# Digits of the one-hot and the normalisations' means and deviations in PSUM; the records by target loaded and filed by GpSimd beside the first ranking

### Which function is being tuned?

```python
def _layernorm(x, axis=-1, eps=1e-05):
    m = jnp.mean(x, axis=axis, keepdims=True)
    v = jnp.var(x, axis=axis, keepdims=True)
    return (x - m) / jnp.sqrt(v + eps)
...
    edge_index = jnp.stack([src, dst])
    h = jnp.maximum(_layernorm(x, axis=-1), 0.0)
    x = x + _L0_gnn_ref(h, edge_index, L0_gnn_W1, L0_gnn_b1, L0_gnn_W2, L0_gnn_b2)
    h = jnp.maximum(_layernorm(x, axis=-1), 0.0)
    x = x + _L1_gnn_ref(h, src, dst, edge_attr_8, ...)
    h = jnp.maximum(_layernorm(x, axis=-1), 0.0)
    x = x + _L2_gnn_ref(h, edge_index, edge_weight, L2_gnn_W0, L2_gnn_b0, L2_gnn_W1, L2_gnn_b1)
    h = jnp.maximum(_layernorm(x, axis=-1), 0.0)
    x = x + _L3_gnn_ref(h, edge_index, edge_attr_2, L3_gnn_W1, L3_gnn_root1, L3_gnn_bias1, L3_gnn_W2, L3_gnn_root2, L3_gnn_bias2)
```

### What does the change do?

`load_records` becomes a helper that works inside a block that it is given, with the engine that clears and files given too. The records by source are loaded as before, by VectorE, ahead of everything. The records by target are loaded inside the first ranking's block, with GpSimd clearing and filing. The 256 digits that the one-hot is compared with are copied to an f32 tile in PSUM, once in each ranking. The mean and the reciprocal deviation of the normalisations lie in PSUM in `att_rows` (both of its normalisations), in the pass over all nodes (`slots`), in `prop_init` and in `slot_pass`; in `pair_rows` and in `prop_steps` they stay in SBUF.

```diff
-def load_records(k, keys, others, attrs, rec):
-
-    nc = k.nc
+def load_records(k, st, block, fill, keys, others, attrs, rec):
+
+
     k.phase("load")
...
+    @fill
+    def _(eng):
+        eng.memset(flat[:, 0:T], NO_KEY).then_inc(cleared, 1)
+        eng.memset(flat[:, T:words * T], 0).then_inc(cleared, 1)
+        eng.memset(rec[:, :, :], 0).then_inc(cleared, 1)
+
+        eng.wait_ge(cleared, 3)
+        eng.wait_ge(landed, 32 * len(parts))
+        at = w0 = 0
+        for _, w in parts:
+            src = flat[:, at:at + w * T].rearrange("p (t w) -> p t w", w=w)
+            eng.tensor_copy(rec[:, :, w0:w0 + w], src).then_inc(filed, 1)
+            at, w0 = at + w * T, w0 + w
+        eng.wait_ge(filed, len(parts))
...
@@ sort_step
+            digits = k.pb("digits", [P, DIG], F32, st)
             ps_cnt = k.pb("ps_cnt", [P, 512], F32, st)
...
             ch = Chain(dve, dve_done)
+            ch.link(dve.tensor_copy(digits[:, :], k.digits[:, :]))
...
                     dig[:, c * HOT:(c + 1) * HOT].rearrange("p (t o) -> p t o", o=1).to_broadcast([P, HOT, DIG]),
-                    k.digits[:, :].rearrange("p (o d) -> p o d", o=1).to_broadcast([P, HOT, DIG]),
+                    digits[:, :].rearrange("p (o d) -> p o d", o=1).to_broadcast([P, HOT, DIG]),
                     ALU.is_equal).then_inc(hot_made, 1)
...
-def ln_buffers(k, st, tag, n):
-
-    b = {x: k.sb(f"{tag}_{x}", [P, n], F32, st) for x in ("sum", "mean", "ssq", "var", "sd", "rstd")}
+def ln_buffers(k, st, tag, n, spread_in=None):
+
+    b = {x: k.sb(f"{tag}_{x}", [P, n], F32, st) for x in ("sum", "ssq", "var", "sd")}
+    if spread_in is None:
+        b |= {x: k.sb(f"{tag}_{x}", [P, n], F32, st) for x in ("mean", "rstd")}
+    else:
+        b |= {"mean": spread_in[:, 0, 0:n], "rstd": spread_in[:, 1, 0:n]}
...
@@ att_rows
-        ln1, ln2 = ln_buffers(k, st, "ln1", G2), ln_buffers(k, st, "ln2", G2)
+        ps_ln = k.pb("ps_ln", [P, 4, G2], F32, st)
+        ln1, ln2 = ln_buffers(k, st, "ln1", G2, ps_ln[:, 0:2, :]), ln_buffers(k, st, "ln2", G2, ps_ln[:, 2:4, :])
...
@@ NormNodes (slots)
-        self.ln = ln_buffers(k, st, "ln", J)
+        self.ln = ln_buffers(k, st, "ln", J, k.pb("ps_ln", [P, 2, J], F32, st))
...
@@ Perceptron (slot_pass has depth 2, prop_steps depth 1)
-        self.ln = ln_buffers(k, st, "mln", n)
+        self.ln = ln_buffers(k, st, "mln", n, k.pb("ps_ln", [P, 2, n], F32, st) if depth > 1 else None)
...
@@ prop_init
-        ln = ln_buffers(k, st, "ln", CH)
+        ln = ln_buffers(k, st, "ln", CH, k.pb("ps_ln", [P, 2, CH], F32, st))
...
@@ gnn_kernel
-            load_records(k, a[s], a[d], [(a["edge_weight"].bitcast(I32).rearrange("(e w) -> e w", w=1), 1)], rec[s])
-            load_records(k, a[d], a[s], [(a["edge_attr_2"].bitcast(I32), 2), (a["edge_attr_8"].bitcast(I32), 8)],
-                         rec[d])
-            sort_step(k, (rec[s], place[s], 0, None))
+            weights = [(a["edge_weight"].bitcast(I32).rearrange("(e w) -> e w", w=1), 1)]
+            attrs = [(a["edge_attr_2"].bitcast(I32), 2), (a["edge_attr_8"].bitcast(I32), 8)]
+            with ExitStack() as first:
+                block = first.enter_context(nc.Block())
+                load_records(k, first, block, block.vector, a[s], a[d], weights, rec[s])
+            sort_step(k, (rec[s], place[s], 0, None),
+                      beside=lambda st, block: load_records(k, st, block, block.gpsimd, a[d], a[s], attrs, rec[d]))
```

More of the change, by code:

```diff
@@ new lines, in load_records @@
+    words = 2 + sum(w for _, w in attrs)
+    flat = k.sb("rec_in", [P, words * T], I32, st)
+    cleared, landed, filed = (k.sem(x, st) for x in ("rec_cleared", "rec_landed", "rec_filed"))
+    parts = [(keys.rearrange("(e w) -> e w", w=1), 1), (others.rearrange("(e w) -> e w", w=1), 1), *attrs]
+    @fill
[11 more added lines that the diff above has]
+        eng.wait_ge(filed, len(parts))
@@ new lines, in _ @@
+    @block.sync
+    def _(sp):
+        sp.wait_ge(cleared, 2)
+        at = 0
+        for ap, w in parts:
+            sp.dma_start(flat[0:FULL_P, at:at + w * T],
+                         ap[0:FULL_P * T, :].rearrange("(p t) w -> p (t w)", t=T)).then_inc(landed, 16)
+            sp.dma_start(flat[FULL_P:FULL_P + 1, at:at + w * TAIL],
+                         ap[FULL_P * T:E, :].rearrange("(p t) w -> p (t w)", p=1)).then_inc(landed, 16)
+            at += w * T
+        sp.wait_ge(landed, 32 * len(parts))
```

### Where does the old version spend its time?

One profiled execution on the slowest core, in us unless ns is written; L12 is line 12 of the kernel. 1 busy time (PEld: TensorE's weight loads), 2 busy tenths in 40 slices (PEclk: granted clock), 3 DMA queues, 4 the chain that ended last, 5 costly groups with the idle time before them and its releaser, 6 DMA issues. The chain is left out here.

```text
span 8753.9 us, 63926 instructions
## 1 busy us (share of the span) xinstructions
PE 4037.6 (46%) x17494; PEld 2931.4 (33%) x17494; DVE 3776.4 (43%) x7617; ACT 1106.3 (13%) x1936; POOL 6035.6 (69%) x5708
## 2 busy tenths in 40 slices
PE   4722600222017675060065555565555565891891
PEld 2311200221003232060054444554445554560560
DVE  5732600556736666522322222222222333691791
ACT  0000000121002221302011111111111121210210
POOL 0777776775757774777677676677777646787786
PEclk9667555565555556555555555555555566995995
DMA  0000200110031110401344444444444432423524
GB/s 7 4 12 6 70 6 17 23 23 12 15 84 22 22 21 16 168 1 47 100 141 135 144 145 140 138 137 140 147 142 140 132 138 79 106 18 56 166 17 72
DMA packets 556216, 658.82 MB, mean 75 GB/s; under 512 B 356361, under 2 KB 404851, under 8 KB 552254
## 3 DMA queue, kind: packets, MB, share of 16 engines
q1 hardware_dynamic: 336098, 507.44, 17.8%
q0 software_dynamic: 219936, 149.29, 10.1%
HBM read 376.68 MB, written 322.53 MB: 80 GB/s over the span
## 5 line engine op out<-in xcount | busy, mean ns | idle before, releaser
L2281 POOL DMA_INDIRECT prop_steps_rows<-table,cols_place x1960 | 1891.8, 965 | 787.0 <-issue 620.5
L2381 PE MATMUL prop_steps_ps<-prop_steps_rows,slots_sums 128*128 128x64 f32 x3920 | 874.6, 423 | 1506.3 <-DMA prop_steps_rows<-table,cols_place 1093.9
L2381 PEld LDWEIGHTS prop_steps_ps<-prop_steps_rows,slots_sums 128*128 128x128 f32 x3920 | 847.4, 331 | 1545.4 <-issue 923.1
L2466 DVE SCALAR_TENSOR_TENSOR prop_steps_ps<-prop_steps_old,cols_keep,prop_steps_ps 128x64 f32<-128x64 f32 x1960 | 391.2, 284 | 1586.1 <-PE prop_steps_ps L2381 1585.5
L2758 POOL DMA_INDIRECT base<-conv_rows_rows_all,spline_to x392 | 635.5, 1621 | 133.6 <-issue 124.6
L193 POOL DMA_INDIRECT rec_src<-sort_rec_stage,sort_rec_idx x392 | 473.1, 1207 | 136.6 <-issue 114.7
L193 POOL DMA_INDIRECT rec_dst<-sort_rec_stage,sort_rec_idx x392 | 427.7, 1091 | 136.5 <-issue 114.7
L227 POOL DMA_INDIRECT att_rows_rows<-in_x_dram,att_rows_idx x392 | 429.8, 1096 | 132.1 <-issue 120.7
L1483 POOL DMA_INDIRECT pair_rows_rows<-x,pair_rows_idx x392 | 406.3, 1036 | 126.5 <-issue 115.2
L2824 PE MATMUL conv_rows_ps_m<-conv_rows_w,conv_rows_zt 128*128 128x320 f32 x1568 | 459.2, 436 | 3.2 <-DVE conv_rows_prod L2971 3.0
L368 PE MATMUL sort_ps_x<-sort_hot,all_identb 128*128 x1568 | 343.0, 339 | 118.0 <-DVE sort_prod L330 115.8
(11 more groups left out here) (501 smaller groups left out, 8440.6 us busy)
## 6 DMA issues: line engine op xcount, KB each, us to landing
prop_steps_old<-table SPq DMA_DIRECT2D x140, 448.0 KB
prop_steps_tot<-total SPq DMA_DIRECT2D x140, 448.0 KB
total<-prop_steps_tot SPq DMA_DIRECT2D x140, 448.0 KB, 2.9
table<-prop_steps_new SPq DMA_DIRECT2D x130, 448.0 KB, 2.8
prop_steps_rows<-table,cols_place POOLq DMA_INDIRECT x1960
xh<-prop_steps_both SPq DMA_DIRECT2D x20, 1250.0 KB
table<-slots_yt SPq DMA_DIRECT2D x30, 832.0 KB
base<-conv_rows_yt SPq DMA_DIRECT2D x130, 192.0 KB, 3.9
```

What stands on the lines that cost most here:

```text
L2281: pool.indirect_dma_start(gb[s][:, t, :], None, tables[q], bass.IndirectOffsetOnAxis(ap=pr.place[:, at:at + 1], axis=0), bounds_check=None ...
L2381: last = pe.matmul(sums_of(c, t, t + 1), sums[:, c * CH + t, :], gb[s][:, t, :], start=True, stop=True)
L2466: last = dve.scalar_tensor_tensor(out=cell, in0=old[s][:, t, :], scalar=pr.keep[:, c * CH + t:c * CH + t + 1], in1=cell, op0=ALU.mult, op1 ...
```

### What were the times without the change?

| | |
|---|---|
| time, median of 3 runs | 8744.76 us (8717.85 to 8775.12) |
| the profiled execution's own time | 8755.63 us |
| its span | 8753.9 us |
| POOL (GpSimd) busy | 6035.6 us, 69% |
| PE busy | 4037.6 us, 46% |
| DVE (VectorE) busy | 3776.4 us, 43% |
| ACT (ScalarE) busy | 1106.3 us, 13% |
| one one-hot piece on DVE (L311, x28) | 7620 ns |
| indirect DMA of a record, median on POOL (L193) | 978 ns |
| stretch from the first ranking's first instruction (77.0) to the first scatter (247.7) | DVE busy 132.9 us, POOL 0.6 us |

### Faster or slower?

Change in run time: -3.2%.

The changed kernel takes 8478.18 us in the median of 4 runs (8455.39 to 8494.02); the kernel before took 8759.94 us in the median of its 4 runs by then. The ratio is 0.9684, with a 95% interval of 0.9639 to 0.9728: 3.2% faster. The medians are 281.8 us apart.

A forecast was written before the change was run, and what follows sets the result against it. GpSimd, issuing indirect DMAs and held while both VectorE operands lie in SBUF, was taken to mostly set the pace; 54 + 131 + 45 + 39 = 269 us off 8745 gives 8476 us, 8435 to 8560 eight times in ten.

The forecast's parts named there:

- The release of GpSimd in the three rankings: In the three rankings with a scatter beside them, seven stretched DMAs each shorten from 7.23 to 0.98 us: 131 us.
- The load of the records by target: It leaves the path before the first ranking, where GpSimd is idle with about 170 us for it: 54 us.
- att_rows, put at 45 us: Stage bound by GpSimd: its 392 gathers, averaging 1096 ns, were held against 0.98 us, giving 45 us.
- The scatter of places beside the pass over all nodes: Stage bound by GpSimd: 196 scatters averaging 1181 ns each lose 0.20 us, giving 39 us.
- prop_init, left out as a few us: The gain in this stage was taken as a few us and left out of the sum.
- slot_pass, put at nothing: This stage waits for VectorE and was said to gain nothing.
- VectorE's instructions were expected to keep their length: VectorE's instructions were expected to take as long after the change as before.
- the way to a slower kernel: Mixed bf16/f32 PSUM comparison still holds GpSimd and takes twice as long: about 8760 us; slower by over 1%: 0.01.

### Why was the prediction right, and in which terms it was off?

The main cause of the gain is that GpSimd is no longer held back while VectorE works. An instruction of VectorE with both inputs in SBUF stretched the indirect DMA that GpSimd issued beside it until the instruction had ended: 7.23 us instead of 0.98 under a one-hot piece of 7.62 us. With the digits in PSUM no record scatter takes over 1.21 us. With those 256 digits moved back to SBUF, as f32 and with nothing else altered, the four sort steps with a scatter went from 1109.4 back to 1229.2 us, where they had been 1229.8 before the change, and the kernel took 8610.8 us instead of 8478.2. With the digits in SBUF and the other operand, the digit of each record, in PSUM, the four steps took 1108.5 us, though a piece still took 7.61 us.

The Trainium skill has this rule in "SBUF — State Buffer", section "Who interferes with whom": an instruction of VectorE with two SBUF inputs contends with a GpSimd instruction that reads SBUF, since its second input comes through the interface that the two share, and one with at most one SBUF input, outside the modes that use both of VectorE's port pairs, doesn't. This case's traces agree, 7.23 against 0.98 us. The same section reports that `tensor_tensor` had not stalled DMAs issued by GpSimd; for the indirect DMAs of this kernel, whose indices lie in SBUF, the measurement says otherwise and decides.

Point by point, the prediction took 269 us off 8745 and came to 8476; measured were 8478.2 us. That the totals agree so closely is in part luck: the 8745 was the median of three runs, that of four was 8760, and between the medians the gain was 281.8 us, 13 more than forecast. The terms are held against the two profiled executions, 269.7 us apart.

- **The release of GpSimd in the three rankings, put at 131 us: 120.4 us.** It was priced as seven DMAs a ranking, each 7.23 - 0.98 us shorter, all of it on the path. By the starts of the first scatter of each step (247.68, 568.51, 888.57 and 1208.81 us before; 197.72, 473.99, 750.08 and 1038.19 after), the first two gave 44.6 and 44.0 us, as priced. The third gave 32.1. In that step a copy of the nodes of 12,500 KB runs beside, from 756 to 798 us. GpSimd, now fast enough to want its first staging buffer again at 786.7 us, waits 11.6 us until its scattered rows have landed (the longest took 31.4 us, the median 2.1). With the digits back in SBUF this wait was gone; in the three other variants, where the record scatters stayed short, it was there, with 11.6 to 12.5 us. The trace has the landing of 490 of the 784 record scatters. Only 23 of these landed over 4 us after GpSimd was done with them, and they were issued between 756.5 and 785.7 us, so under the copy; before the change there were 5, again under the copy. That the copy delays the rows is read from this; the kernel was not run without the copy.
- **The load of the records by target, put at 54 us: 49.9 us.** With the load put ahead again alone, the first scatter came 52.3 us later. The prediction let the load run beside the ranking at no cost to it; yet GpSimd's clearing held two short instructions of VectorE, which took 1.71 and 2.73 us instead of 0.32 and 0.26, and the copy of the digits adds 0.43. This term can be read so closely because the granted clock in the last 110 us of the first ranking was 0.95 to 1.00 in all three traces; in a run where it was 0.50 to 0.59 there, the ranking took 21 us longer.
- **att_rows, put at 45 us: 56.9 us.** The mechanism was right and the size was off, since the gathers of that stage were measured against 0.98 us, the undisturbed length of a record scatter. An undisturbed gather takes 0.952 us (their median before), and 392 x (1.096 - 0.952) is 56.4 us. With the normalisations back in SBUF 53.4 us returned.
- **The scatter of places beside the pass over all nodes, put at 39 us: 40.2 us**. With the normalisations in SBUF 40.5 us returned.
- **prop_init, left out as a few us: 10.1 us.** Its 196 gathers took 197.4 us before and 187.6 in the changed kernel. With the normalisations in SBUF they took 192.0, and 4.5 us returned: 12 gathers took over 1.05 us there, 22 before and 2 in the changed kernel. Why fewer were caught there than before stays open. **slot_pass, put at nothing:** 1.8 us longer, and with its clock it varied by more: 350.5 to 362.4 us among four traces in which its code is the same.
- **VectorE's instructions were expected to keep their length**, and those that now read PSUM did: the one-hot piece 7620 ns before, 7612 after; the subtraction of the mean in att_rows 2026 ns before, 2020 after. So the way to a slower kernel that the prediction named, a mixed comparison that takes twice as long and still holds GpSimd, did not occur. What missed are the two short instructions beside GpSimd's clearing.

The sum of the terms came within 1 us of the profiled difference because errors of size cancelled: in us, -11 for the rankings, -4 for the load, +12 for att_rows, +1 for slots, +10 for prop_init, -2 for slot_pass, and -6 in stages that the change doesn't touch. What carried the forecast was to look at GpSimd's DMAs one by one, at the stages that they set, rather than at VectorE's time, which the change leaves as it was.

### What carries over to other kernels?

Where GpSimd issues indirect DMAs without a pause and paces the stage, compare the longest of them with the median: if the longest ends with an instruction of VectorE that reads two SBUF operands, put the smaller, broadcast one in PSUM, whichever of the two it is (here both ways gave back the same: 1109.4 and 1108.5 us). Price it as the sum of the stretching, against the undisturbed length of that very kind of DMA, and count it only where GpSimd ends last. An engine set free then meets the next limit sooner, here rows that landed late beside a bulk copy, so look at what else is in flight at that time.

### What did the runs show of the hardware?

- Holding goes both ways. Beside GpSimd's memsets of 1.90 and 2.82 us, VectorE's `tensor_scalar` and cast from SBUF to SBUF over 196 columns took 1.71 and 2.73 us instead of 0.32 and 0.26. They ended at 24.69 and 27.45 us, about 0.1 us behind the memsets (24.58 and 27.33). In the variant with the digit of each record in PSUM, the cast wrote to PSUM and took 0.37 us beside the same memset. The Trainium skill, "SBUF — State Buffer", section "Who interferes with whom", says that copy, cast and `tensor_scalar` can take both of VectorE's port pairs and that whoever issues first keeps the shared one for its whole instruction; the trace agrees, the ends 0.1 us behind the memsets.
- The mixed comparison cost nothing: bf16 against f32 from PSUM, with either operand there, took 7612 and 7614 ns in the median for 7168 columns, and all bf16 from SBUF 7620.
- The first ranking, the same code in the changed kernel and in the one with the normalisations in SBUF, ran from 82 to 190 us at a mean granted clock of 0.99 (2.4 GHz nearly throughout) in one profiled execution and 0.55 (1.2 GHz for most of it) in the other, with the same work before it, and its end moved by 21 us.
